# Four products ahead of the value transposes in block 1, two clearings moved on GpSimd, and the last bias and ReLU on VectorE

**Profile.** The page is one execution under the profiler, slowest core; times in us unless marked ns, Lnnn a source line. Parts: engine busy times, 40 slices in busy tenths (PEclk is TensorE's granted clock), DMA queues, the critical chain, the costliest instruction groups (busy, mean ns, idle before and its releaser), DMA issues.

```text
span 518.7 us, 11256 instructions
## 1 busy us (share of the span) xinstructions
PE 457.8 (88%) x3349; PEld 391.8 (76%) x3349; DVE 433.6 (84%) x692; ACT 412.2 (79%) x550; POOL 283.2 (55%) x192
## 2 busy tenths in 40 slices
PE   1797799999999999999999799999995599999994
PEld 0594688888888889888887246999992136899993
DVE  4898588898999888888989875698999897589897
ACT  5386898999999898999899987878774188887871
POOL 6634656666566665666666400477881000187884
PEclk9799899999999999999999799999997889999998
DMA  5500000000000000000000000000000000000001
GB/s 139 123 3 1 1 1 3 1 0 0 0 0 0 0 0 0 0 0 0 0 0 0 2 1 1 1 0 1 0 0 1 1 0 1 1 1 0 0 1 41
DMA packets 3507, 4.21 MB, mean 8 GB/s; under 512 B 1769, under 2 KB 2732, under 8 KB 3482
## 3 DMA queue, kind: packets, MB, share of 16 engines
q1 hardware_dynamic: 2956, 3.41, 2.5%
q10 hardware_dynamic: 528, 0.52, 0.3%
HBM read 2.36 MB, written 0.52 MB: 6 GB/s over the span
## 4 chain that ended last, share of the span: by engine, by line
PE 62%; DVE 17%; issue 11%; ACT 5%; DVEq 2%; POOL 1%; DMA 1%; ACTq 0%; POOLq 0%
PE PB L1354 23%; PE PB L1248 17%; DVE VAL L852 5%; PE PB L1336 4%; PE PB L1190 4%; DVE PROD L840 4%; PE PB L1232 3%; PE PB L1320 3%; PE PB L1255 3%; PE PB L1419 1%; PE PB L1201 1%; PE PB L1264 1%; ACT HAT L683 1%; DVE XR L787 1%; DMA X<-in_x 1%
## 5 line engine op out<-in xcount | busy, mean ns | idle before, releaser
L1248 PE MATMUL PB<-ARENA,HAT 128*128 x1152 | 181.7, 300 | 0.4 <-issue 0.4
L1248 PEld LDWEIGHTS PB<-ARENA,HAT 128*128 128x128 f32 x1152 | 161.9, 190 | 2.8 <-issue 0.7
L840 DVE TENSOR_TENSOR PROD<-PB,ROWH 128x480 f32<-128x480 f32 x192 | 118.1, 652 | 27.0 <-PE PB L1248 22.0
L1354 PEld LDWEIGHTS PB<-ARENA,HAT 128*128 128x128 f32 x1152 | 128.8, 192 | 3.3 <-issue 3.3
L1354 PE MATMUL PB<-ARENA,HAT 128*128 x1152 | 129.1, 275 | 2.4 <-ACT ARENA L690 2.4
L683 ACT ACTIVATE HAT<-ROWH,PCONST 32x1152 f32<-32x1152 f32 x72 | 90.2, 1253 | 11.0 <-PE PB L1354 10.1
L530 ACT ACTIVATE HAT<-PB 128x512 f32<-128x512 f32 x153 | 86.0, 594 | 8.2 <-PE PB L1232 8.1
L406 POOL TENSOR_TENSOR PROD<-PROD 128x720 f32<-128x720 f32 x32 | 53.8, 1681 | 64.0 <-DVE PROD L840 64.0
L538 ACT ACTIVATE HAT<-HAT,PCONST 128x1024 f32<-128x1024 f32 x66 | 82.8, 1255 | 0.5
L852 DVE TENSOR_REDUCE VAL<-PROD 128x144 f32<-128x1440 f32 x64 | 78.8, 1273 | 4.6 <-DVE PROD L840 0.8
L1232 PE MATMUL PB<-ARENA,SELB 110*128 (+1 forms) x306 | 58.8, 273 | 3.7 <-ACT HAT L530 2.7
(11 more groups left out here) (159 smaller groups left out, 578.4 us busy)
## 6 DMA issues: line engine op xcount, KB each, us to landing
X<-in_x SPq DMA_DIRECT2D x1, 512.0 KB, 4.1
ARENA<-PROD SPq DMA_DIRECT2D x4, 128.0 KB, 2.8
out<-RES SPq DMA_DIRECT2D x1, 512.0 KB, 2.6
ROWD<-in_selb SPq DMA_DIRECT2D x1, 495.0 KB
TOGEN<-in_togen SPq DMA_DIRECT2D x1, 288.0 KB
WR<-in_wr SPq DMA_DIRECT2D x2, 144.0 KB, 2.3
ARENA<-RES ACTq DMA_DIRECT2D x2, 128.0 KB, 3.3
ARENA<-RES SPq DMA_DIRECT2D x2, 128.0 KB, 3.6
```

The source lines that it names most:

```text
L840: ins = nc.vector.tensor_tensor(prod.rearrange("p (m r w) -> p m r w", m=nb, w=w), z.rearrange("p (m r w) -> p m r w", m=nb, w=w), rowh.un ...
L1248: ins = nc.tensor.matmul(o, lhs, rhs, start=True, stop=True)
L1354: ins = nc.tensor.matmul(Z_BANK[j * 2 + k][:, (t - a) * R_COLS:(t - a + 1) * R_COLS].rearrange("p (y o) -> p y o", y=R_WIN), HATR[:, parit ...
```

**Starting point.**

| | us |
|---|---|
| measured time, median of 3 runs | 514.33 (514.3 to 518.36) |
| the profiled execution's own time | 520.59 |
| its span in the profile | 518.7 |
| PE busy | 457.8 (88%) |
| DVE busy | 433.6 (84%) |
| ACT busy | 412.2 (79%) |
| POOL busy | 283.2 (55%) |

**Task.**

```python
om = jnp.einsum('bchw,oc->bohw', z, om_w) + om_b[None, :, None, None]
offset = om[:, :off_ch].reshape(B_, G, K * K, 2, H_, W_)
mask = jax.nn.sigmoid(om[:, off_ch:]).reshape(B_, G, K * K, H_, W_)
...
val = _bilinear(fg, py, px) * mask[:, :, :, None]
wr = dcn_w.reshape(G, CG, CG, K * K)
out = jnp.einsum('bgtchw,goct->bgohw', val, wr) + dcn_b.reshape(1, G, CG, 1, 1)
feat_align = jax.nn.relu(out.reshape(B_, OUT_NC, H_, W_))
return feat_align + feat_arm
```

**Modification.** It has four parts. On PE the transposes of a tile stand behind its fourth product bank (k = 3) instead of the third. On ACT the copy of the transposed values of an odd tile stands behind the absolute values of chunks 2 and 3, and at the loop's end the hats are cleared in parts of 1536, 768 and 2304 columns with the last copy behind the second. On POOL the clearings of VALT and YACC stand behind the 16 remainders of the offsets instead of ahead of them. The last 256 columns of bias and ReLU are made by DVE instead of ACT.

```diff
--- before.py
+++ after.py
@@ -363,8 +363,6 @@
             nc.gpsimd.memset(YR[:, :], 0.0).then_inc(yr_zero, 1)
             nc.gpsimd.memset(XR[:, :, 0:H + 2:H + 1, :], 0.0).then_inc(border_zero, 1)
             nc.gpsimd.memset(XR[:, :, 1:H + 1, 0:W:W - 1], 0.0).then_inc(border_zero, 1)
-            nc.gpsimd.memset(VALT[:, :, :, :], 0.0)
-            nc.gpsimd.memset(YACC[:, :], 0.0).then_inc(S0["y_zero"], 1)
 
 
             for j in range(STEPS):
@@ -372,6 +370,8 @@
                 tiles = slice(STEP * j, STEP * (j + 1))
                 nc.gpsimd.tensor_tensor(XP[:, tiles, :, 2 * XG:3 * XG], XREST[j % 2], XP[:, tiles, :, XG:2 * XG],
                                         ALU.subtract).then_inc(x_parts, 1)
+            nc.gpsimd.memset(VALT[:, :, :, :], 0.0)
+            nc.gpsimd.memset(YACC[:, :], 0.0).then_inc(S0["y_zero"], 1)
 
             def row_hats():
 
@@ -586,8 +586,8 @@
                             absolute(1 - u, nfill, used, (0, 1))
                             row_absolute(nfill)
                             column_hat(1 - u, nfill, GROUPS[0])
+                            absolute(1 - u, nfill, used, (2, 3))
                             values(event0 + step * STEP, (b - 1) % B, 1)
-                            absolute(1 - u, nfill, used, (2, 3))
                             row_hat(nfill)
                             absolute(1 - u, nfill, used, (4,))
                             column_hat(1 - u, nfill, GROUPS[1])
@@ -603,11 +603,11 @@
                     nc.scalar.activation(RES[:, 0:EARLY], YACC[:, RCOLS:RCOLS + EARLY], ACT.Relu,
                                          bias=BIAS[:, 0:1]).then_inc(S0["half_made"], 1)
                     act.wait_ge(S0["z_ready"], done0 + (TILES * 6 + SEED))
-                    third = FILL_COLS // 3
+                    ends = (0, FILL_COLS // 3, FILL_COLS // 2, FILL_COLS)
                     for k in range(3):
-                        part = HAT[:, FILL_COLS + k * third:FILL_COLS + (k + 1) * third]
+                        part = HAT[:, FILL_COLS + ends[k]:FILL_COLS + ends[k + 1]]
                         nc.scalar.activation(part, part, ACT.Copy, scale=0.0).then_inc(half_zero, 1)
-                        if k == 0:
+                        if k == 1:
                             values(event0 + TILES, B - 1, 1)
 
 
@@ -664,8 +664,6 @@
                 transposed_offsets(q)
             act.wait_ge(ld_w0, 128)
             sample()
-            act.wait_ge(s["y_zero"], 2)
-            nc.scalar.activation(RES[:, EARLY:HW], YACC[:, RCOLS + EARLY:], ACT.Relu, bias=BIAS[:, 0:1]).then_inc(s["x_done"], 1)
 
             def row_layer(s, n, bias, modulated):
 
@@ -873,6 +871,7 @@
 
 
                 fills = dve.snap(far * ((NWIN - 1) * (STEPS + 1)) + (STEPS + 1))
+                y_end = dve.snap(far * ((NWIN - 1) * (ROUNDS + 1)) + (ROUNDS + 1 + SEED))
                 row_end, hat_end = dve.snap(fills * STEP + SEED), dve.snap(fills * len(GROUPS) + SEED)
                 with dve.Fori(0, far * (NWIN - 1) + 1) as v:
                     fill0 = dve.snap(v * (STEPS + 1))
@@ -906,6 +905,7 @@
                                                 ALU.subtract).then_inc(s["rel_ready"], 1)
                 dve.wait_ge(s["row_ready"], row_end)
                 dve.wait_ge(s["hat_done"], hat_end)
+                dve.wait_ge(s["y_done"], y_end)
 
             s = S0
             link(nc.vector.memset(REL[:, TILES * NREL:], 0.0))
@@ -972,7 +972,8 @@
                 link(nc.vector.tensor_tensor(px, Z_BANK[1 + j][:, :], px, ALU.add))
             sample()
 
-            nc.vector.memset(TMASK[:, :], 0.0).then_inc(s["y_zero"], 1)
+            nc.vector.tensor_scalar(RES[:, EARLY:HW], YACC[:, RCOLS + EARLY:], BIAS[:, 0:1], 0.0,
+                                    ALU.add, ALU.max).then_inc(s["x_done"], 1)
             dve.wait_ge(s["x_done"], 1)
             nc.vector.tensor_tensor(RES[:, EARLY:HW], X[:, EARLY:HW], RES[:, EARLY:HW], ALU.add).then_inc(s["x_added"], 1)
             dve.wait_ge(s["x_added"], 1)
@@ -1296,7 +1297,7 @@
 
                                         pe.wait_ge(s["hat_done"], (nfill - 1) * len(GROUPS) + (SEED + NEEDS[k]))
                                     products(u, t, b, rows, n0, (k,))
-                                    if k == K - 1:
+                                    if k == K:
                                         transposes(event, val00 + tile * 2, 1 - t)
                                 if b == 0 and t == 0:
                                     contract(event, round0 + i)
```

**Predicted.** The prediction took the loop as bound by PE, busy 203.3 of 216 us and idle mainly awaiting VectorE's reductions. Loop 6.7, start 2 and tail 0.6, less 0.3 for delays, gave 9 us less: 505.3 us, range 500.5 to 510.5.

**After the run.** Faster: a run takes 0.74% less time than it did.

The kernel after takes 514.35 us, median of 20 runs (513.15 to 517.65). The kernel before, run beside it, takes 519.31 us, median of 20 (514.3 to 520.92). The ratio is 0.9926 with a 95% interval of 0.9904 to 0.9948, which is 3.8 us of 519.31; the medians differ by 5.0 us. That is 0.7 to 1.0% faster where 9 us were forecast, and the time lies above the range. The runs of the kernel before fall into two groups, 514 to 516 and 518 to 521 us; the 514.33 us that the forecast started from belongs to the first, and the profiled run of before to the second.

A forecast was written before the change was run, and what follows sets the result against it.

The forecast's parts named there:

- PE's wait for the reductions closes: Sampling loop: with the fourth bank ahead of the transposes, PE's 0.43 us gap per tile closes; loop 6 to 7 us less.
- The waits of PE's last distance chunks for ScalarE: Sampling loop: the eighth chunk now stands ahead of the transposes, so PE waits some 0.4 us more per step.
- ScalarE's copy behind two more absolute values: Sampling loop, ScalarE's order: the prediction names no term and no size for this copy's later place.
- The start: Before the loop: without POOL's clearings beside VectorE's cast to SELB, PE's 3.5 us wait path gets 2 us shorter.
- The clearings behind the offsets: Behind the last remainder: clearings of about 3.8 us nearly fit POOL's idle time, 43.0 to 47.75 us; 0.3 us allowed for delays.
- The tail: Block's end: ReLU on VectorE saves the hand-over and 0.5 us of ScalarE, 0.6 us together.

**Why the prediction was wrong.**

The forecast was 9 us less: 6.7 in the sampling loop, 2 at the start, 0.6 in the tail, less 0.3 for the clearings in their new place. By the traces it was 4.9 at the start and 2.3 in the loop less 2.5 in the tail, and by 20 runs of each kernel the ratio was 0.9926 (0.9904 to 0.9948), 519.31 to 514.35 us by the medians. The predicted time of 505.3 us was 9 us too low: 4 us of it are the gain, 5.0 instead of 9, and 5 us are the starting point, 514.33 us from three runs where 20 runs gave 519.31. Without the start, which gave 2.9 us more than forecast, the gain would have missed by more; that is luck.

**The main cause.** Two of the change's parts took back what its central part, the later transposes, earned: ScalarE's copy of the transposed values was moved to where it comes too late for PE's contraction, and the last bias and ReLU were moved to VectorE at a moment when GpSimd clears a buffer. With both put back and the rest of the change kept, the kernel took 506.86 us, 7.5 us less than with them; the copy alone is 5.5 us of this (512.40 to 506.86 us) and the tail 2.0 us (514.35 to 512.40 us). What was left over as the gain is in the main the start: the kernel with nothing changed but the two moved clearings had a median of 515.39 us against 519.48 (ratio 0.9962, 0.9914 to 1.0009), and one of its ten runs took as long as 13 of 19 of the kernel before.

- **PE's wait for the reductions closes: right.** It went from 12.1 to 0.9 us. With the copy put back a round of eight tiles took 53.72 us against 55.89 before, and the whole loop 208.51 against 217.36 us, 8.85 less, where 6.7 were forecast. (The forecast's own working gives 6.1 us by the step of 13.68 that becomes 13.3, and 7.4 by the 0.86 us of idle time that becomes 0.4; 6.7 lies between.)
- **The waits of PE's last distance chunks for ScalarE: right in kind, in another place.** The forecast had 0.4 us in every step. In the traces, by the lengths of the tiles, three of four steps have little of it and one tile in eight takes 7.7 us instead of 6.3 to 6.5. With the transposes left where they were in odd tiles, that tile fell to 7.0 us, the other odd tiles rose from 6.5 to 6.85 us, and the time was the same, 506.76 us. So the eighth chunk ahead of the transposes is 0.7 us of that tile; the rest stays open.
- **ScalarE's copy behind two more absolute values: the step that failed.** The forecast gave the new order of ScalarE no price; it looked at the distance chunks, which profit from it, and not at who waits for the copy. Nobody waits for three of a round's four moved copies. At the first tile of a round PE contracts as soon as its products are done, 2.45 us behind the start of the transposes, and the copy ended at 3.25 us: PE stood about 1.0 us in each of the three later rounds, and the tile became 8.8 instead of 7.8 us long, 2.9 us in all. The loop's first round varied: PE waited 0.78, 1.94 and 2.34 us there in three traces with the moved copy, and none to 1.35 us in five with the copy in its old place. Where it waited 1.94 and 2.34 us the mean granted clock of 60 to 66 us was 0.72 and 0.55, between its two levels (2.4 GHz is 1.00, 1.2 GHz is 0.50), and six products took up to 1.8 us in place of 0.98; where it waited 0.78 us the clock stayed at 1.00. That putting the copy back gave 5.5 us is measured; how much of the 2.6 us beyond the three rounds is the copy's place in the first one is not separated.
- **The start: the right cause, mis-sized and in only some executions.** GpSimd's clearings and VectorE's casts hold each other up: the cast to SELB took 3.97 us in the trace of before and 0.94 after, and the first reduction came 4.9 us earlier, where 2 were forecast. The forecast took 2 us off PE's wait of 3.5 us; PE's column transposes began 2.8 us earlier. It did not count that PE, after those 3.5 us without work, ran them at a granted clock of 0.50 from 20 to 24 us (1.00 after): 6.5 us in place of 4.3. And the kernel before very likely had this hold-up only in part of its runs, those of 518 to 521 us: the 514.33 us from which the forecast subtracted belongs to the others, and the lowest runs with only the clearings moved, 514.2 us, are no lower than the lowest before, 514.1 us. No trace of the kernel before at 514 us was taken. Whether the clock can be kept up by filling work alone stays open: with one and a half more filling products on PE before the transposes the kernel took 518.92 us against 519.48, and its trace is of an execution (515.82 us) in which the cast took 1.58 us.
- **The clearings behind the offsets: right.** They took 2.65 and 1.16 us, GpSimd still waited 1.04 us behind them, and from the last extremum of the offsets to GpSimd's first row operation it was 4.5 us before and after, so that the 0.3 us allowed for delays did not come.
- **The tail: wrong in sign.** VectorE's 256 columns took 3.10 us and not about 0.4, since GpSimd was clearing 4607 columns from 279.08 to 283.02 us. With this clearing held back the same operation took 0.35 us, and with it back on ScalarE, where it took 0.51 us beside the clearing, the kernel took 512.40 us. The forecast had just read the same collision at the start of the kernel and did not look for it at the end, where GpSimd's clearing (285.84 to 289.78 us) stood in the trace of before beside ScalarE's old operation (288.37 us).

**What to carry to other kernels.**

Where a producer's work moves later in one engine's stream, price every copy behind it by its earliest consumer and not by its usual one: one of the four moved copies in a round had a consumer that came 2.45 us behind the start of the transposes, and it made the round about 1.0 us longer. Before an elementwise operation goes from ScalarE to VectorE, look at what GpSimd does in the same microseconds. And where a time before is a median of few runs, see whether the profiled run is of the same length (520.59 against 514.33 us here), before a gain that rests on its rows is subtracted from that time.

**What the runs showed of the hardware.**

In these traces a cast, a copy or an operation with scalars of VectorE and a clearing of GpSimd, both in SBUF, wait for each other whole, and who comes first decides who waits: in one trace VectorE's cast took 3.97 us and GpSimd's clearing of 256 columns 0.45 us, in another the cast 1.58 and the same clearing 3.11 us, ending 0.25 us behind VectorE's next copy. VectorE's additions of two tensors didn't take part: the one to RES took 0.43 us for 256 columns beside the clearing of HAT in the kernel before, and 0.43 us with that clearing held back. The Trainium skill says so on its page "SBUF — State Buffer", section "Who interferes with whom": the pair of ports that the two engines share is a lock for a whole instruction, which casts, copies and operations with scalars may take on VectorE, while one with two inputs from SBUF contends only with a GpSimd instruction that reads. The traces agree in all these cases: 3.10 us beside the clearing against 0.35 us without it, and 11.51 against 8.95 us for the 16 operations with scalars that write XR.

So a clearing that is held back from one operation of VectorE can meet the next: here 2.75 us were gained at the first, and the 16 operations behind it became 2.56 us longer in sum. What that costs depends on who waits for them: PE, which begins before the last of them is done, began its next products 7.19 us behind their start instead of 6.58 us, 0.61 us more.
